# Maximum over pairs for the norms' floor, and the Newton step of the norms on GpSimd

## The chip, the cores and the metric

The kernel runs on one core of a Trainium2 chip. The metric is device time in microseconds for one execution. The core's engines are TensorE (PE; its weight loads are PEld), VectorE (DVE), ScalarE (ACT), GpSimd (POOL) and SyncE (SP). Each runs its own list of instructions in order, and semaphores order them against each other.

## The reference, cut to what matters

The input `x` has 8 sequences of 256 tokens and 128 features. A modulated linear layer is followed by six transformer layers; behind them stand a recurrent cell over 256 steps and a quantised output layer. The change concerns the attention of the six layers, where each head's query and key are normalised before the rotary embedding:

```python
def l2norm(t):
    return t / jnp.maximum(jnp.linalg.norm(t, axis=-1, keepdims=True), 1e-12)
...
q = l2norm(q) * qs
k = l2norm(k) * ksc
q = q * cos * scale + rotate_half(q) * sin * scale
k = k * cos * inv + rotate_half(k) * sin * inv
out = local_attention(q, k, v)     # windows of 32 tokens, QK_SCALE = 8
```

There are 16 heads of 64 features. The kernel rotates first and multiplies with the reciprocal norm afterwards, which is the same since the norm is one number per token and head.

## The kernel before, in words

The 8 sequences are split into two groups of four, the 256 tokens into four chunks of 64. One unit is a layer, a chunk and a group: 6 x 4 x 2 = 48 units. In a unit the 128 partitions hold 4 sequences x 32 tokens, and the two windows of the chunk give four tiles of keys and queries: K0, Q0, K1, Q1 (numbered t = 0 to 3), each of 128 x 1024 (16 heads x 64). Two loops run over the layers and, within a layer, over the chunks, with two units written out in the loop's body. The list of an engine interleaves by hand the `head` of unit n (projections, norms, rotary, scores) with the `tail` of unit n-1 (second softmax, attention output, output projection, layer norm, feed-forward). An engine that comes to a wait holds everything written behind it.

One tile t goes through the engines as follows:

- PE projects it into PSUM (`project`, L366). ScalarE squares it into `sq` (`squares`, L641).
- VectorE (`rope`) multiplies the PSUM tile with the two tables (L830, L831), sums the squares of each head (L835), and clamps the 16 sums from below (L837).
- GpSimd adds the two rotary products (L326), as soon as L831 has ended.
- ScalarE takes a logarithm and an exponential of the 16 sums (`norms`, L645 and L647), which gives a first value `r0` of the reciprocal norm. VectorE refines it by one Newton step of three instructions (`newton`, L842, L844, L847).
- GpSimd multiplies the rotated tile with the result (L331). PE transposes it (`turn`, L377) and ScalarE copies it out of PSUM (L667, L677, L688, L700).

VectorE's order around this is: rope 0; sums of the old unit's second softmax (L876, L878); Newton 0; rope 1; transposition of the old probabilities (L884); Newton 1; rope 2; Newton 2; transposition of the attention output (L918); rope 3; the residual sum (L924) and two copies with the token shift (L736); Newton 3; layer norm. GpSimd's order is: add 0, scale 0, the product of the old unit's probabilities with their reciprocal sums (L316), add 1, scale 1, add 2, scale 2, add 3, scale 3, and L316 for the new unit's first window. On PE the output projection (L494) follows turn 2, and turn 3 stands among the scores behind the mean (L501) and the variance (L506). On ScalarE the norms of tile 2 stand ahead of the copies of V1 and Q0 (L675, L677), and PE's projection of Q1 waits for the copy of Q0.

Of the kernel before, what the change touches and what calls it, by code (L numbers as in the profile page):

```python
# [21 lines left out]
ALU = mybir.AluOpType  # L22
# [6 lines left out]
P = 128  # L29
# [47 lines left out]
def build(nc, xT, condT, w_cond, wq, wk, wv, scales, wo, w1, w2, smalls, w_cell, b_cell, w_out, b_out,  # L77
          tables, masks, ident, outT):
    with ExitStack() as ctx:
# [3 lines left out]
        def sem(name):  # L83
# [34 lines left out]
        rot2 = sb("rot2", [P, 2, 1024])  # L118
        ss = sb("ss", [P, 4, HEADS])
# [89 lines left out]
        def after(n):  # L209

            return n + 1 + CREDIT
# [82 lines left out]
        def _(pool):  # L294
# [9 lines left out]
            pool.memset(consts[:, 0:1], float(10 * np.log(2.0)))  # L304
# [14 lines left out]

            def iteration(head, tail):  # L320
                for t in range(4):
                    buf = t % 2
                    if head:
                        n = unit(*head)
                        pool.wait_ge(s["rope_" + kq[t]], after(n))
                        pool.tensor_tensor(rot[:, buf, :], rot[:, buf, :], rot2[:, buf, :],  # L326
                                           ALU.add).then_inc(s["add_" + kq[t]], 1)

                        pool.wait_ge(s["norm_" + kq[t]], after(n))
                        pool.wait_ge(s["add_" + kq[t]], after(n))  # L330
                        pool.tensor_tensor(kv_order(rot[:, buf, :]), kv_order(rot[:, buf, :]),  # L331
                                           rn[:, t, :].unsqueeze(2).broadcast_to([P, HEADS, DH]),
                                           ALU.mult).then_inc(s["scaled_" + kq[t]], 1)
                    if tail and t == 0:
                        normalise(1, unit(*tail))
                if head:
                    normalise(0, n)
# [284 lines left out]
        def _(act):  # L622
# [27 lines left out]
            def iteration(head, tail):  # L650
# [7 lines left out]
                if tail:  # L658
                    act.wait_ge(s["sub1"], after(tn))
                    act.activation(prob[:, 1], prob[:, 1], ACT.Exp, scale=8.0).then_inc(s["exp1"], 1)  # L660
# [37 lines left out]
                if head:  # L698
# [4 lines left out]
                    act.activation(prob[:, 0], prob[:, 0], ACT.Exp, scale=8.0).then_inc(s["exp0"], 1)  # L703
# [29 lines left out]
        def _(dve):  # L733
# [85 lines left out]
            def rope(t, n, c):  # L819
# [15 lines left out]
                dve.tensor_reduce(ss[:, t, :], kv_order(sq[:, buf, :]), AX.X, ALU.add).then_inc(s["ss_" + kq[t]], 1)  # L835
                dve.wait_ge(s["ss_" + kq[t]], after(n))
                dve.tensor_scalar(ss[:, t, :], ss[:, t, :], 1e-24, None, ALU.max).then_inc(s["ssc_" + kq[t]], 1)  # L837

            def newton(t, n):

                dve.wait_ge(s["ex_" + kq[t]], after(n))
                dve.tensor_tensor(rr[:, t, :], r0[:, t, :], r0[:, t, :], ALU.mult).then_inc(s["n1_" + kq[t]], 1)  # L842
                dve.wait_ge(s["n1_" + kq[t]], after(n))
                dve.scalar_tensor_tensor(rr[:, t, :], rr[:, t, :], -0.5, ss[:, t, :], ALU.mult,  # L844
                                         ALU.mult).then_inc(s["n2_" + kq[t]], 1)
                dve.wait_ge(s["n2_" + kq[t]], after(n))
                dve.scalar_tensor_tensor(rn[:, t, :], rr[:, t, :], 1.5, r0[:, t, :], ALU.add,  # L847
                                         ALU.mult).then_inc(s["norm_" + kq[t]], 1)
# [38 lines left out]
            def iteration(head, tail):  # L887
# [12 lines left out]
                if head:  # L900
                    newton(0, n)
                    if starts:
                        make_tables(l, 0, 0, 2, "tables_Q")
                    rope(1, n, c)
                if tail:
                    turn_probs(1, tn)
                if head:
                    newton(1, n)
                    rope(2, n, c)
                    newton(2, n)  # L910
# [18 lines left out]
                if head:  # L929
                    newton(3, n)  # L930
# [158 lines left out]
```

## Time and profile before

| what | value |
|---|---|
| median of three runs | 2781.74 us (2772.82 to 2795.56) |
| span of the profiled execution | 2778.8 us |
| PE busy | 2257.2 us, 81% |
| DVE busy | 2027.1 us, 73% |
| ACT busy | 962.3 us, 35% |
| POOL busy | 1005.0 us, 36% |
| chain that ended last, by engine | DVE 44%, PE 28%, ACT 15%, issue 13% |
| mean granted clock of TensorE | 0.948 |

The profile shows one execution. Its own time outside of the trace isn't given; its span lies 2.9 us under the median of the runs. A busy share is an average over stages with different limits. The chain that ended last is followed back from the last instruction, at each step to what released it; "issue" is time in which the engine waited for nothing that the profile shows. The 48 units lie between 32 and about 2340 us; the rest of the span, behind them, is the recurrent cell.

### The profile page before, as it was taken

Reading aid. Unit: us, or ns where it says so; the run is one execution under the profiler, and the core shown is the slowest. Engines: PE = TensorE matmul, PEld = TensorE weight load, DVE = VectorE, ACT = ScalarE, POOL = GpSimd, SP = SyncE. Lnnn points to the kernel's source line nnn. Section 1 sums busy time; section 2 is a strip of 40 time slices with the busy share of each in tenths; the row PEclk is TensorE's granted clock in tenths of the full one; section 3 lists DMA queues with packets and bytes.
Section 4 is the critical chain, followed back from the end, with each engine's and each line's share of the span. In section 5 each row is a group of like instructions: output and inputs, shape, how many; then the busy total and the mean of one; then the engine's idle time right before and its main releaser. Section 6 shows DMA issues by size and latency. Waiting matters only on the chain.

```text
span 2778.8 us, 97689 instructions
## 1 busy us (share of the span) xinstructions
PE 2257.2 (81%) x43915; PEld 1413.7 (51%) x43915; DVE 2027.1 (73%) x3602; ACT 962.3 (35%) x1608; POOL 1005.0 (36%) x497
## 2 busy tenths in 40 slices
PE   4887888887878878788878788787788786999997
PEld 2554555555555545555555555455555554455554
DVE  5887788888878787888888788877888884332333
ACT  2334343434434433434343343434343442111110
POOL 3443434343434444343534344443434341000000
PEclk8999999999999999999999999999999998997998
DMA  2000011000001000110000110001100000000000
GB/s 78 25 25 25 25 48 42 25 26 25 32 34 42 25 25 25 48 41 25 26 25 27 39 42 25 25 25 48 41 25 26 25 18 24 1 4 1 4 5 4
DMA packets 23319, 76.82 MB, mean 28 GB/s; under 512 B 3697, under 2 KB 6002, under 8 KB 22642
## 3 DMA queue, kind: packets, MB, share of 16 engines
q10 hardware_dynamic: 13824, 50.34, 4.5%
q1 hardware_dynamic: 9074, 19.96, 2.1%
q8 instruction: 375, 6.14, 1.0%
q14 instruction: 46, 0.38, 0.0%
HBM read 18.91 MB, written 1.05 MB: 7 GB/s over the span
## 4 chain that ended last, share of the span: by engine, by line
DVE 44%; PE 28%; ACT 15%; issue 13%; DVEq 1%; ACTq 0%; DMA 0%; SPq 0%; POOL 0%
PE pair L366 8%; DVE rot L831 8%; DVE ss L835 6%; PE att L575 5%; DVE ss L837 5%; DVE rot L830 5%; ACT sq L641 4%; DVE mx L867 3%; PE pair L525 2%; ACT L625 2%; DVE prob L870 2%; DVE sm L876 2%; PE pair L580 2%; PE pair L377 2%; PE att L412 2%
## 5 line engine op out<-in xcount | busy, mean ns | idle before, releaser
L366 PE MATMUL pair<-wqkv_s,xs 128*128 128x512 f32 x1152 | 621.7, 649 | 141.4 <-ACT qT L677 67.6
L326 POOL TENSOR_TENSOR rot<-rot 128x1024 f32<-128x1024 f32 x192 | 452.2, 2355 | 716.2 <-DVE rot L831 716.2
L331 POOL TENSOR_TENSOR rot<-rot,rn 128x1024 f32<-128x1024 f32 x192 | 369.6, 1925 | 269.0 <-DVE rn L847 269.0
L412 PEld LDWEIGHTS att<-v,probT 32*32 32x32 f32 x24576 | 301.5, 104 | 193.9 <-issue 190.7
L366 PEld LDWEIGHTS pair<-wqkv_s,xs 128*128 128x128 f32 x1152 | 228.7, 209 | 305.9 <-issue 196.7
L412 PE MATMUL att<-v,probT 32*32 32x64 f32 x24576 | 363.8, 221 | 5.5 <-issue 5.4
L830 DVE TENSOR_TENSOR rot<-pair,tab 128x1024 f32<-128x1024 f32 x192 | 234.0, 1219 | 169.0 <-ACT sq L641 163.7
L641 ACT ACTIVATE sq<-pair 128x1024 f32<-128x1024 f32 x192 | 196.6, 1024 | 391.9 <-PE pair L366 391.8
L316 POOL TENSOR_TENSOR prob<-prob,rs 128x1024 f32<-128x1024 f32 x96 | 182.6, 1902 | 330.6 <-DVE rs L878 330.6
L377 PE MATMUL pair<-id_f,rot 128*128 128x128 f32 x1536 | 205.4, 277 | 60.9 <-DVE rot L831 55.0
L377 PEld LDWEIGHTS pair<-id_f,rot 128*128 128x128 f32 x1536 | 174.5, 142 | 133.1 <-POOL rot L331 100.7
L645 ACT ACTIVATE lg<-ss 128x16 f32<-128x16 f32 x192 | 41.0, 214 | 580.9 <-DVE ss L837 580.9
L1006 DVE SCALAR_TENSOR_TENSOR kept_part<-gates,hist 128x8 f32<-128x8 f32 x256 | 42.9, 168 | 261.7 <-ACT gates L728 255.5
L494 PE MATMUL pair<-oT,wo_s 128*128 128x256 f32 x768 | 181.9, 391 | 63.0 <-ACT kT L688 50.1
L831 DVE TENSOR_TENSOR rot<-pair,tab 128x1024 f32<-128x1024 f32 x192 | 233.1, 1214 | 0.0
L835 DVE TENSOR_REDUCE ss<-sq 128x16 f32<-128x1024 f32 x192 | 231.8, 1208 | 0.0
L580 PE MATMUL pair<-mask,id_b 128*128 128x512 bf16 x768 | 225.3, 405 | 0.0
L575 PEld LDWEIGHTS att<-hist,cellh 128*128 128x128 f32 x1024 | 148.7, 205 | 137.1 <-DVE hist L1009 129.5
L837 DVE TENSOR_SCALAR ss<-ss 128x16 f32<-128x16 f32 x192 | 207.1, 1078 | 6.7
L494 PEld LDWEIGHTS pair<-oT,wo_s 128*128 128x128 f32 x768 | 144.5, 193 | 92.6 <-ACT kT L688 51.5
L575 PE MATMUL att<-hist,cellh 128*128 128x8 f32 x1024 | 161.7, 267 | 25.2 <-DVE hist L1009 12.2
L728 ACT ACTIVATE gates<-att 128x16 f32<-128x16 f32 x256 | 47.1, 184 | 357.1 <-PE att L575 357.1
(125 smaller groups left out, 3072.9 us busy)
## 6 DMA issues: line engine op xcount, KB each, us to landing
kT<-kT ACTq DMA_DIRECT2D x48, 512.0 KB, 3.7
v<-v ACTq DMA_DIRECT2D x48, 512.0 KB, 2.9
wqkv_s<-wv SPq DMA_DIRECT2D x6, 512.0 KB, 5.0
wqkv_s<-wk SPq DMA_DIRECT2D x6, 512.0 KB, 5.8
wqkv_s<-wq SPq DMA_DIRECT2D x6, 512.0 KB, 3.8
wo_s<-wo SPq DMA_DIRECT2D x6, 512.0 KB, 3.5
w_s<-w SPq DMA_DIRECT2D x6, 341.0 KB, 3.9
w_s<-w SPq DMA_DIRECT2D x6, 192.0 KB, 3.7
```

The costliest lines, as they stand in the source:

```text
L326: pool.tensor_tensor(rot[:, buf, :], rot[:, buf, :], rot2[:, buf, :], ALU.add).then_inc(s["add_" + kq[t]], 1)
L331: pool.tensor_tensor(kv_order(rot[:, buf, :]), kv_order(rot[:, buf, :]), rn[:, t, :].unsqueeze(2).broadcast_to([P, HEADS, DH]), ALU.mult). ...
L366: mm = pe.matmul(pair[:, par, 512 * half:512 * half + 512], xs[:, w].rearrange("p b i -> p (b i)"), wqkv_s[:, col + 512 * half:col + 512 * ...
L377: mm = pe.transpose(pair[:, par, 128 * hp:128 * hp + 128], rot[:, t % 2, 128 * hp:128 * hp + 128], id_f[:])
L412: mm = pe.matmul(att[32 * row:32 * row + 32, b, 64 * (4 * w + q):64 * (4 * w + q) + 64], probT[32 * b:32 * b + 32, w, r, hp, half, :], v[t ...
L494: mm = pe.matmul(bank_y, wo_s[:, k, :], oT[:, :, :, k // 2, k % 2, :].rearrange("p b w i -> p (b w) i"), start=(k == 0), stop=(k == 7))
L575: mm = pe.matmul(att[:, blk, cols[half]:cols[half] + B], cellh[:, D * half:D * half + D], hist[:, t, :], start=False, stop=True, skip_grou ...
L641: act.activation(sq[:, t % 2, :], pair[:, PAIR_OF[t], :], ACT.Square).then_inc(s["sq_" + kq[t]], 1)
L830: dve.tensor_tensor(kv_order(rot[:, buf, :]), src, table(kind), ALU.mult)
L831: dve.tensor_tensor(rot2[:, buf, :].rearrange("p (h q x) -> p h q x", q=2, x=DH // 2)[:, :, ::-1, :], src.rearrange("p h (q x) -> p h q x" ...
L835: dve.tensor_reduce(ss[:, t, :], kv_order(sq[:, buf, :]), AX.X, ALU.add).then_inc(s["ss_" + kq[t]], 1)
L837: dve.tensor_scalar(ss[:, t, :], ss[:, t, :], 1e-24, None, ALU.max).then_inc(s["ssc_" + kq[t]], 1)
```

## The change

The sums of squares are written to every second place of a new tile `ss_floor`, whose other places hold 1e-24 from the start; the clamp becomes a reduction by maximum over each pair, from 128x32 to 128x16. It now waits for the Newton step of the same tile in the unit before. The Newton step leaves VectorE and is written on GpSimd as four `tensor_tensor` instructions, between the add and the scaling of the tile. So that it needs no constant factor, the start value is taken smaller by the square root of two (9.5 ln 2 in place of 10 ln 2), the step is (1.5 - s r r) r, and the exponential of the scores has the scale 16 in place of 8.

```diff
+        ss_floor = sb("ss_floor", [P, 4, HEADS, 2])
+        three_halves = sb("three_halves", [P, HEADS])
...
-            pool.memset(consts[:, 0:1], float(10 * np.log(2.0)))
+            pool.memset(ss_floor[:], 1e-24)
+            pool.memset(three_halves[:], 1.5)
+            pool.memset(consts[:, 0:1], float(9.5 * np.log(2.0)))
...
+            def newton(t, n):
+
+                pool.wait_ge(s["ex_" + kq[t]], after(n))
+                pool.tensor_tensor(rr[:, t, :], r0[:, t, :], r0[:, t, :], ALU.mult).then_inc(s["n1_" + kq[t]], 1)
+                pool.wait_ge(s["n1_" + kq[t]], after(n))
+                pool.tensor_tensor(rr[:, t, :], rr[:, t, :], ss[:, t, :], ALU.mult).then_inc(s["n2_" + kq[t]], 1)
+                pool.wait_ge(s["n2_" + kq[t]], after(n))
+                pool.tensor_tensor(rr[:, t, :], three_halves[:], rr[:, t, :], ALU.subtract).then_inc(s["n3_" + kq[t]], 1)
+                pool.wait_ge(s["n3_" + kq[t]], after(n))
+                pool.tensor_tensor(rn[:, t, :], rr[:, t, :], r0[:, t, :], ALU.mult).then_inc(s["norm_" + kq[t]], 1)
...
+                        newton(t, n)
                         pool.wait_ge(s["norm_" + kq[t]], after(n))
...
-                    act.activation(prob[:, 1], prob[:, 1], ACT.Exp, scale=8.0).then_inc(s["exp1"], 1)
+                    act.activation(prob[:, 1], prob[:, 1], ACT.Exp, scale=16.0).then_inc(s["exp1"], 1)
...
-                dve.tensor_reduce(ss[:, t, :], kv_order(sq[:, buf, :]), AX.X, ALU.add).then_inc(s["ss_" + kq[t]], 1)
+                dve.tensor_reduce(ss_floor[:, t, :, 0], kv_order(sq[:, buf, :]), AX.X,
+                                  ALU.add).then_inc(s["ss_" + kq[t]], 1)
                 dve.wait_ge(s["ss_" + kq[t]], after(n))
-                dve.tensor_scalar(ss[:, t, :], ss[:, t, :], 1e-24, None, ALU.max).then_inc(s["ssc_" + kq[t]], 1)
...
+                dve.wait_ge(s["norm_" + kq[t]], n + CREDIT)
+                dve.tensor_reduce(ss[:, t, :], ss_floor[:, t], AX.X, ALU.max).then_inc(s["ssc_" + kq[t]], 1)
...
-                    newton(0, n)
...
-                    newton(1, n)
                     rope(2, n, c)
-                    newton(2, n)
...
-                if head:
-                    newton(3, n)
```

## Rows read from the trace of the kernel before

**Rows 1.** Page: the chain that ended last, shares of the span by line.
```profile
PE pair L366 8%; DVE rot L831 8%; DVE ss L835 6%; PE att L575 5%; DVE ss L837 5%; DVE rot L830 5%; ACT sq L641 4%; DVE mx L867 3%; PE pair L525 2%; ACT L625 2%; DVE prob L870 2%; DVE sm L876 2%; PE pair L580 2%; PE pair L377 2%; PE att L412 2%
```

**Rows 2.** Tile `ss`: duration in ns min/median/max, first and last start.
```profile
L835 DVE TENSOR_REDUCE ss<-sq x192: 1195/1209/1212, 34.0 to 2298.1; 128x16 f32<-128x1024 f32 x192
L837 DVE TENSOR_SCALAR ss<-ss x192: 174/1303/1320, 35.3 to 2299.3; 128x16 f32<-128x16 f32 x192
```

**Rows 3.** Timeline of unit 21, tiles 0 and 1: start us, us, engine, line [idle before].
```profile
1031.76 2.35 POOL L326 TENSOR_TENSOR rot<-rot 128x1024 f32<-128x1024 f32 x1 [7.24 <-DVE rot L831]
...
1032.84 1.30 DVE L837 TENSOR_SCALAR ss<-ss 128x16 f32<-128x16 f32 x1
...
1034.42 0.31 ACT L647 ACTIVATE r<-lg,consts 128x16 f32<-128x16 f32 x1
...
1035.82 0.18 DVE L847 SCALAR_TENSOR_TENSOR rn<-rr,r 128x16 f32<-128x16 f32 x1
...
1036.08 1.90 POOL L331 TENSOR_TENSOR rot<-rot,rn 128x1024 f32<-128x1024 f32 x1 [1.97 <-DVE rn L847]
...
1036.23 1.12 PE L366 MATMUL pair<-wqkv_s,xs 128*128 128x512 f32 x2 [0.24 <-ACT v L665]
...
1037.94 1.90 POOL L316 TENSOR_TENSOR prob<-prob,rs 128x1024 f32<-128x1024 f32 x1
...
1038.41 1.06 PE L377 MATMUL pair<-id_f,rot 128*128 128x128 f32 x8 [1.05 <-DVE rot L831]
...
1039.42 0.45 DVE L837 TENSOR_SCALAR ss<-ss 128x16 f32<-128x16 f32 x1
```

**Rows 4.** Groups by line and form: busy us, mean ns | idle before.
```profile
L777 DVE TENSOR_REDUCE qa<-wq_s 128x4 f32<-128x128 f32 x1 | 0.3, 277 | 0.0
...
L300 POOL MEMSET edge<- 128x8 f32 x1 | 0.1, 105 | 0.0
```

**Rows 5.** Waits: us in total, times, longest us.
```profile
PE pair L377 <- DVE rot L831: 55.0, 48, 1.5
```

**Rows 6.** Timeline of the same unit, tile 2.
```profile
1045.05 2.35 POOL L326 TENSOR_TENSOR rot<-rot 128x1024 f32<-128x1024 f32 x1 [0.46 <-DVE rot L831]
...
1046.67 1.04 PE L377 MATMUL pair<-id_f,rot 128*128 128x128 f32 x8
...
1047.47 0.22 ACT L645 ACTIVATE lg<-ss 128x16 f32<-128x16 f32 x1 [4.89 <-DVE ss L837]
...
1048.84 1.01 ACT L677 ACTIVATE qT<-pair 128x1024 f32<-128x1024 f32 x1
...
1049.90 1.98 PE L366 MATMUL pair<-wqkv_s,xs 128*128 128x512 f32 x4 [1.32 <-ACT qT L677]
```

**Rows 7.** Timeline of the same unit, tile 3 and the residual sum.
```profile
1053.92 3.72 PE L494 MATMUL pair<-oT,wo_s 128*128 128x256 f32 x16 [1.15 <-ACT kT L688]
...
1055.42 2.36 POOL L326 TENSOR_TENSOR rot<-rot 128x1024 f32<-128x1024 f32 x1 [4.79 <-DVE rot L831]
...
1057.81 0.43 DVE L924 TENSOR_TENSOR x<-pair,x 128x256 f32 x1
...
1058.27 0.59 DVE L736 TENSOR_SCALAR xs<-x 64x256 f32 x2
...
1059.56 1.90 POOL L331 TENSOR_TENSOR rot<-rot,rn 128x1024 f32<-128x1024 f32 x1 [1.79 <-DVE rn L847]
```

**Rows 8.** Timeline: the copies that gather unit 21's tokens.
```profile
1022.61 1.90 POOL L316 TENSOR_TENSOR prob<-prob,rs 128x1024 f32<-128x1024 f32 x1 [6.78 <-DVE rs L878]
...
1024.00 0.96 DVE L736 TENSOR_SCALAR xs<-x 64x256 f32 x2
```

**Rows 9.** Stretch at the loop's edge: PE, PEld, DVE, ACT, POOL busy, PEclk, DMA.
```profile
1070.00:1079.00 9.00, 6.48 (x13) 3.16 (x13) 4.82 (x8) 1.70 (x3) 0.14 (x1) 0.62 0.06 21
```

**Rows 10.** Timeline: the first projections of unit 21 and of unit 22.
```profile
1025.54 1.89 PE L366 MATMUL pair<-wqkv_s,xs 128*128 128x512 f32 x4
...
1073.84 5.98 PE L366 MATMUL pair<-wqkv_s,xs 128*128 128x512 f32 x8 [2.52 <-issue]
```

More of the change, by code:

```diff
@@ L702, in iteration @@
                     act.wait_ge(s["sub0"], after(n))
-                    act.activation(prob[:, 0], prob[:, 0], ACT.Exp, scale=8.0).then_inc(s["exp0"], 1)
+                    act.activation(prob[:, 0], prob[:, 0], ACT.Exp, scale=16.0).then_inc(s["exp0"], 1)
                 if tail:
@@ L834, in rope @@
                                   ALU.mult).then_inc(s["rope_" + kq[t]], 1)
-                dve.tensor_reduce(ss[:, t, :], kv_order(sq[:, buf, :]), AX.X, ALU.add).then_inc(s["ss_" + kq[t]], 1)
+                dve.tensor_reduce(ss_floor[:, t, :, 0], kv_order(sq[:, buf, :]), AX.X,
+                                  ALU.add).then_inc(s["ss_" + kq[t]], 1)
                 dve.wait_ge(s["ss_" + kq[t]], after(n))
-                dve.tensor_scalar(ss[:, t, :], ss[:, t, :], 1e-24, None, ALU.max).then_inc(s["ssc_" + kq[t]], 1)
[L839 to L848, printed above, removed]
+                dve.wait_ge(s["norm_" + kq[t]], n + CREDIT)
+                dve.tensor_reduce(ss[:, t, :], ss_floor[:, t], AX.X, ALU.max).then_inc(s["ssc_" + kq[t]], 1)
             def tokens(c, g, n):
```

2 rows, old and new, of the table names are left out of this document.

## Prediction

> **What bounds the kernel now.** I first read the chain that ended last, by line [rows 1]. It passes through four engines in turn, so no engine is the limit by itself: what counts is who is late at each hand-over. One entry looks wrong for what it does: the clamp L837, which touches 16 elements per partition, holds 5% of the span, some 139 us. Next the view of the tile `ss` [rows 2]: the big reduction in front (L835, 1024 elements) takes 1195 to 1212 ns in all 192 cases, while the clamp takes 174 ns at best and 1303 ns as median. The timeline tells why. In the first tile of a unit GpSimd's add runs from 1031.76 to 1034.11; the clamp starts at 1032.84 and ends at 1034.14, when the add ends [rows 3]. In the second tile it starts at 1039.42, ends at 1039.87, and GpSimd's product before it ended at 1039.84 [rows 3]. So the clamp waits until GpSimd has finished the instruction that it is in, and some 1.1 us of its 1.3 are a wait. The reduction L835 runs beside the same add and never waits.
>
> There are 48 units of four tiles (192 clamps). I cut a unit at the starts of its ropes and ask for each stretch what the change frees and what is late next. All times are of unit 21 (counted from 0).
>
> **The clamp becomes a maximum over pairs.** It is a `tensor_reduce` of 32 elements. The nearest rows are 277 ns for a reduction of 128 elements [rows 4] and 174 ns for the undisturbed clamp [rows 2]; I take 0.19 us, near the lower, as it has 32. That it doesn't wait for GpSimd I take from L835. So each clamp on the path gives up to 1.30 - 0.19 = 1.11 us; its added wait, for the Newton step of the unit before, has long been met and I charge 0.04. What is left is 1.07 us.
>
> **Newton goes to GpSimd.** Three VectorE instructions leave, of 0.18 us each by the last of them, which ends at 1036.00 in the first tile [rows 3]. Four GpSimd instructions come, each waiting for the one before, between a tile's add and its scaling; behind them in GpSimd's queue stand that scaling and, in the first tile, the product with the old unit's probabilities; PE's turn of the tile waits for the scaling. No row shows so small a GpSimd operation with two inputs. The nearest is a memset of 8 elements, 105 ns [rows 4], one stream where these have three (two read, one written): from 0.105 to three times that plus 16 elements at the add's 2.3 ns each (2.35 us for 1024) [rows 3], 0.36. The hand-over I take from L847 (ends 1036.00) to GpSimd's scaling (starts 1036.08), 0.08 [rows 3]. Four steps are then 0.74 to 1.76 us. I take 1.1 (0.2 + 0.08 a step), nearer the memset, as the count of elements is small.
>
> **First to third rope.** The clamp of tile 0 ends 1.1 earlier, the logarithm and exponential behind it too: they end at 1034.73 now [rows 3], at 1033.6 then, before the add does (1034.11). Newton runs to 1035.2, the scaling (1.90) to 1037.1 instead of 1037.98. The second rope starts 1.5 earlier on VectorE (1.1 and some 0.4 of the three instructions). PE's turn of the tile stands at 1038.41 and waited 1.05 us for that rope; PE's work before it ended at 1036.23 + 1.12 = 1037.35 [rows 3]. So the turn moves to 1037.4 and PE is late next, not GpSimd (0.25 us of cover, gone at a Newton step of 1.35). What follows is PE's program and the squares, up to the third rope: all of it moves by the same amount. The view of waits sums exactly this wait over the 48 units: 55.0 us [rows 5]. **Term 1: -55.**
>
> **Third to fourth rope.** ScalarE sat idle 4.89 us until the clamp of tile 2, then does two small steps, the V copy and the Q copy, which releases the last projection at 1049.90 [rows 6]. All of it can move by 1.07: the Q copy from 1048.84 to 1047.77, just behind PE's turn that it also needs (1046.67 + 1.04 = 1047.71) [rows 6]. **Term 2: -1.07 x 48 = -51.** GpSimd's load there: the product with the probabilities ends at 1039.0, the second tile's add, Newton and scaling at 1044.4, the third tile's add (due at 1045.05 - 1.05 = 1044.0 [rows 6]) at 1046.7, Newton at 1047.8, scaling at 1049.7. PE wants it behind the last projection, at 1051.88 - 2.12 = 1049.8 [rows 6]. It is just in time; each tenth that Newton takes longer counts three times from here on, since three tiles' steps lie in this queue.
>
> **Fourth rope to the next unit.** The fourth clamp's 1.1 us buys little: the residual sum L924 started at 1057.81, but also needs the output projection, which ends at 1053.92 + 3.72 = 1057.64 [rows 7]. That gives 0.13. Against it: the two copies L736 behind the sum, 0.59 us together [rows 7], are of the kind that waits for GpSimd. The same two in another place took 0.96, started at 1024.00 with GpSimd busy until 1022.61 + 1.90 = 1024.51 [rows 8]. Before, GpSimd was idle then: the add ended at 1057.78 and the scaling started at 1059.56, since VectorE did Newton only behind the copies [rows 7]. Now Newton and the scaling run there. With four steps from 1057.8 to 1058.9 the copies (1058.14 to 1058.74) fall among Newton's steps and each waits for part of one, 0.14 on average. **Term 3: (2 x 0.14 - 0.13) x 48 = +7.** From the layer norm on nothing moves: Newton for tile 3 was hidden behind PE's mean, and the last turn stands behind the variance in PE's order. Outside the 48 units (start, recurrent cell) nothing changes. ScalarE's doubled scale, the new constants and two memsets at the start cost nothing.
>
> **Sum.** -55 - 51 + 7 = -99 us. The profiled execution has a span of 2778.8 us, 2.9 under the median of the runs, 2781.74, which also holds what lies around it: 2781.7 - 99 = 2683 us.
>
> **Rivals.** (a) *Newton on GpSimd is long and its scaling overtakes the copies.* If the four steps take 1.4 us or more, the third tile's scaling is late by three times the excess, the last turn, the output projection and the sum with it, while the fourth tile's scaling is late by only one: it then starts ahead of the second copy, which is held for its 1.9 us, and mean, variance and all behind wait. At the upper bound, 1.76: term 1 falls to 0.7 a unit, term 2 stays 1.07, the sum is 1.45 late and the copies end 3.2 late: +1.4 x 48 = +69, 2850 us. For it: nothing shows these operations, and the cover is 0.25 us. Against: the memset's 105 ns, and that GpSimd let the waiting clamp in between two queued instructions of its own (1039.42) [rows 3]. It is the case on the other side. The Trainium skill speaks against the change here: its page "GPSIMD Engine Reference", section 4.1, keeps elementwise work on VectorE, and section 3.1 gives 4497 ns for a GpSimd add of 2048. By that figure and the add's row a step is an estimate of 0.25 us plus the hand-over, 1.3 for four, and the sum would be near 2712, inside the forecast's own spread; no row shows it for 16 elements.
>
> (b) *The maximum over pairs waits for GpSimd too.* Then Newton starts 0.5 after the add's end, the second rope is only 0.5 earlier, and of all terms some 0.45 a unit is left: 2781.7 - 22 = 2760. Against it stand the 192 reductions that never waited.
>
> (c) *The clock.* At a loop's edge PE idled 2.52 us, and in the stretch from 1070 to 1079 the granted clock averaged 0.62, between its two levels, 1.2 and 2.4 GHz [rows 9, 10]. There eight matmuls took 5.98 us; at the other edge of this pair of units four of them took 1.89 [rows 10], so 5.98 - 2 x 1.89 = 2.2 us hang on the clock. Of 48 units 24 end at such an edge; the change doesn't shorten the idle time there, but shifts it. If half of them change side it is 26 us, either way. This widens the range, no more.
>
> **How the numbers follow.** Forecast 0.76, (a) 0.16 (three quarters of it slower, the rest, at steps around 1.4, near no change), (b) 0.08. The forecast's own spread: at the low end term 3 is -6 (cheap steps, copies that never wait) and the clock gives 26, 2781.7 - 55 - 51 - 6 - 26 = 2644; at the high end steps of 1.35 cost 3 x 0.25 x 48 = 36 more and the clock 26, 2745. The range reaches on to (b), 2644 to 2765, and leaves (a) out. The three runs before differ by 23 us, so about 1% is what a measurement here can tell from no change. Faster by over 1% (under 2754) 0.75, within 1% 0.13, slower 0.12.
>
> **What would show it.** In the changed profile: L837's successor at 0.2 us in all 192 cases; the wait of PE's first turn for the second rope gone; ScalarE's wait for the clamp in the third tile shorter by 1.1; L924 waiting for PE's output projection; the copies behind it not over 0.9 us together; the four small GpSimd steps 1.1 us from add to scaling. The prediction is wrong if the steps take over 1.4, if a copy shows close to 2 us, or if the pair maximum shows 1.3.

## The result, and the profile after

The changed kernel takes 2671.39 us (median of four runs, 2667.12 to 2674.59) beside 2778.64 us for the kernel before in the same series (2772.82 to 2795.56). The ratio is 0.9597, 95% interval 0.9544 to 0.9651: faster by 107 us. Predicted were 2683 us, with a range of 2644 to 2765. The profiled execution after took 2667.12 us and has a span of 2665.3 us, so 1.8 us lie outside the span; against the span before, 2778.8 us, it is 113.5 us shorter.

The page of the changed kernel: the chain that ended last, by engine and by line.

```profile
PE 41%; DVE 22%; ACT 14%; issue 12%; POOL 10%; DVEq 1%; DMA 0%; SPq 0%; ACTq 0%; POOLq 0%
PE pair L382 12%; PE pair L510 7%; PE att L591 6%; PE att L428 4%; POOL rot L341 4%; PE pair L393 4%; POOL rot L347 3%; DVE mx L875 3%; DVE rot L847 3%; PE pair L541 3%; ACT L641 2%; DVE prob L878 2%; POOL prob L320 2%; ACT kT L704 2%; ACT sq L657 2%
```

VectorE's share of the chain fell from 44% to 22%, and the clamp, 5% before [rows 1], is gone from it. PE leads the chain now, and GpSimd, which had no entry worth naming, holds 10%.

The views of the tiles `ss` and `rr` after (ns min/median/max, first and last start in us), beside [rows 2]:

```profile
L856 DVE TENSOR_REDUCE ss<-ss_floor x192: 185/186/189, 34.1 to 2203.2; 128x16 f32<-128x32 f32 x192
...
L327 POOL TENSOR_TENSOR rr<-r x192: 207/217/944, 35.3 to 2204.5; 128x16 f32<-128x16 f32 x192
L329 POOL TENSOR_TENSOR rr<-rr,ss x192: 222/223/921, 35.8 to 2204.7; 128x16 f32<-128x16 f32 x192
L331 POOL TENSOR_TENSOR rr<-three_halves,rr x192: 222/223/350, 36.1 to 2205.0; 128x16 f32<-128x16 f32 x192
L333 POOL TENSOR_TENSOR rn<-rr,r x192: 222/223/375, 36.4 to 2205.3; 128x16 f32<-128x16 f32 x192
```

The maximum over pairs takes 185 to 189 ns in all 192 cases: it never waits for GpSimd. The maxima of 944 and 921 ns on L327 and L329 stand out; they come back below.

The timeline of one unit after, the answer to [rows 3, 6, 7] (start us, us, engine, line, [idle before <-releaser]). It is unit 22, the first of the two in the loop's body, where the rows of before show unit 21, the second; the tiles go through the engines in the same order in both:

```profile
1036.83 2.36 POOL L341 TENSOR_TENSOR rot<-rot 128x1024 f32<-128x1024 f32 x1 [11.05 <-DVE rot L847]
1037.91 0.19 DVE L856 TENSOR_REDUCE ss<-ss_floor 128x16 f32<-128x32 f32 x1
...
1039.13 0.23 POOL L327 TENSOR_TENSOR rr<-r 128x16 f32<-128x16 f32 x1
1039.44 0.22 POOL L329 TENSOR_TENSOR rr<-rr,ss 128x16 f32<-128x16 f32 x1
...
1040.04 0.22 POOL L333 TENSOR_TENSOR rn<-rr,r 128x16 f32<-128x16 f32 x1
1040.34 1.90 POOL L347 TENSOR_TENSOR rot<-rot,rn 128x1024 f32<-128x1024 f32 x1
1041.30 1.12 PE L382 MATMUL pair<-wqkv_s,xs 128*128 128x512 f32 x2 [0.24 <-ACT v L681]
1042.30 1.09 PE L393 MATMUL pair<-id_f,rot 128*128 128x128 f32 x8
...
1048.96 1.21 DVE L851 TENSOR_REDUCE ss_floor<-sq 128x16 f32<-128x1024 f32 x1
1049.44 2.36 POOL L341 TENSOR_TENSOR rot<-rot 128x1024 f32<-128x1024 f32 x1
...
1052.96 1.90 POOL L347 TENSOR_TENSOR rot<-rot,rn 128x1024 f32<-128x1024 f32 x1
1052.98 1.98 PE L382 MATMUL pair<-wqkv_s,xs 128*128 128x512 f32 x4 [0.24 <-ACT qT L693]
1054.91 0.85 PEld L393 LDWEIGHTS pair<-id_f,rot 128*128 128x128 f32 x8 [0.77 <-POOL rot L347]
1054.91 1.09 PE L393 MATMUL pair<-id_f,rot 128*128 128x128 f32 x8
...
1061.02 0.42 DVE L929 TENSOR_TENSOR x<-pair,x 128x256 f32 x1 [1.16 <-PE pair L510]
1061.48 0.59 DVE L752 TENSOR_SCALAR xs<-x 64x256 f32 x2
...
1062.23 1.90 POOL L347 TENSOR_TENSOR rot<-rot,rn 128x1024 f32<-128x1024 f32 x1
```

Four things are to be seen. The maximum over pairs (1037.91) ends at 1038.10, in the middle of GpSimd's add. Each Newton step takes 0.22 us and the next starts 0.30 after it, so four cost 1.2 us. PE's first turn (1042.30) follows its projection without a wait. And GpSimd has no slack left: its third add starts at 1049.44, when the scaling before it ends, 0.4 us after its own products (the reduction L851, next on VectorE, had started at 1048.96), and the third scaling ends at 1054.86, just before PE's last projection does (1052.98 + 1.98 = 1054.96).

The waits after (us in total, times, longest us):

```profile
PE pair L393 <- DVE rot L847: 1.6, 1, 1.6
...
PE pair L393 <- POOL rot L347: 13.3, 8, 5.1
...
DVE x L929 <- PE pair L510: 75.5, 48, 5.5
```

The first is what [rows 5] became: 55.0 us in 48 waits, now one of 1.6. The second says that PE's turns wait for GpSimd's scaling in 8 places only. The third is new as a regular wait: the residual sum stands ready and waits for the output projection in all 48 units, as forecast.

**Where the time went.** The first and last start of the first rotary product (four for each unit) and of one step of the recurrent cell cut the span into parts. The kernel before:

```profile
L830 DVE TENSOR_TENSOR rot<-pair,tab x192: 1183/1225/1227, 31.8 to 2295.8; 128x1024 f32<-128x1024 f32 x192
...
L1006 DVE SCALAR_TENSOR_TENSOR kept_part<-gates,hist x256: 157/168/169, 2362.3 to 2761.3; 128x8 f32<-128x8 f32 x128
...
32.00:2296.00 2264.00, 1826.12 (x41087) 1165.81 (x41086) 1841.52 (x2667) 892.36 (x1322) 992.46 (x476) 0.96 0.08 30
...
2362.00:2761.00 399.00, 373.84 (x1917) 207.72 (x1916) 133.71 (x831) 50.74 (x258) 0.00 (x0) 0.92 0.01 3
```

The changed kernel (the last two lines of each fence are stretches: length, busy time of PE, PEld, DVE, ACT and POOL, granted clock, DMA share, GB/s):

```profile
L846 DVE TENSOR_TENSOR rot<-pair,tab x192: 1160/1224/1226, 30.6 to 2199.7; 128x1024 f32<-128x1024 f32 x192
...
L1009 DVE SCALAR_TENSOR_TENSOR kept_part<-gates,hist x256: 157/168/169, 2266.6 to 2647.7; 128x8 f32<-128x8 f32 x128
...
31.00:2200.00 2169.00, 1798.62 (x40711) 1171.27 (x41086) 1546.73 (x2094) 902.59 (x1322) 1159.73 (x1240) 0.96 0.09 32
...
2266.00:2648.00 382.00, 355.28 (x1884) 195.35 (x1920) 133.76 (x834) 50.98 (x259) 0.00 (x0) 0.98 0.01 3
```

From first to last rope 2264.0 us became 2169.1, at the same granted clock of 0.96: 94.9 us, which is the change's own work (forecast: 99). The cell, from 2362.3 to 2761.3 before, took 399.0 us and takes 381.1 now. Its code is not touched; its granted clock was 0.92 and is 0.98. So 17.9 us of the 113.5 are the clock of a stretch that the change doesn't enter. The rest is 1.2 us ahead of the first rope, and half a microsecond the other way.

I cut each unit at its rope starts, as the prediction did, and summed over the 48 units (47 for the last part):

| part | before, us | after, us | difference | forecast |
|---|---|---|---|---|
| first to third rope | 644.7 | 585.5 | -59.2 | -55 |
| third to fourth rope | 509.4 | 456.8 | -52.6 | -51 |
| fourth rope to the next unit's first | 1109.9 | 1126.8 | +16.9 | +7 |

In a second profile of the changed kernel (e8_after_again, below) the three parts are 585.5, 458.1 and 1132.6 us: the last one differs by 5.8 us between two executions of one kernel.

### The profile page after: what moved, and what is told of

The parts are those of the page before. It is cut to its first block, busy times and chain, and to the rows that moved or that the text cites. A ratio compares the mean times of both kernels' runs of the same rounds, so it can differ in the third digit from the quotient of the medians.

```text
span 2665.3 us, 97664 instructions
## 1 busy us (share of the span) xinstructions
PE 2212.5 (83%) x43500; PEld 1407.8 (53%) x43915; DVE 1730.6 (65%) x3026; ACT 972.6 (36%) x1608; POOL 1173.3 (44%) x1267
## 4 chain that ended last, share of the span: by engine, by line
PE 41%; DVE 22%; ACT 14%; issue 12%; POOL 10%; DVEq 1%; DMA 0%; SPq 0%; ACTq 0%; POOLq 0%
PE pair L382 12%; PE pair L510 7%; PE att L591 6%; PE att L428 4%; POOL rot L341 4%; PE pair L393 4%; POOL rot L347 3%; DVE mx L875 3%; DVE rot L847 3%; PE pair L541 3%; ACT L641 2%; DVE prob L878 2%; POOL prob L320 2%; ACT kT L704 2%; ACT sq L657 2%
## 5 line engine op out<-in xcount | busy, mean ns | idle before, releaser
L851 DVE TENSOR_REDUCE ss_floor<-sq 128x16 f32<-128x1024 f32 x192 | 231.8, 1208 | 0.0
L393 PE MATMUL pair<-id_f,rot 128*128 128x128 f32 x1536 | 210.3, 281 | 22.9 <-POOL rot L347 13.3
L591 PEld LDWEIGHTS att<-hist,cellh 128*128 128x128 f32 x1024 | 138.7, 194 | 137.1 <-DVE hist L1012 130.0
L596 PE MATMUL pair<-mask,id_b 128*128 128x512 bf16 x731 | 206.7, 384 | 2.4 <-issue 0.2
L923 DVE STREAM_TRANSPOSE oT<-att 128x512 f32<-128x512 f32 x192 | 120.4, 684 | 112.4 <-PE att L428 112.2
L591 PE MATMUL att<-hist,cellh 128*128 128x8 f32 x1024 | 156.6, 261 | 24.4 <-DVE hist L1012 9.8
L541 PE MATMUL pair<-hh,w_s 128*128 128x256 f32 (+1 forms) x288 | 100.8, 502 | 86.3 <-DVE hh L949 86.3
```

Source lines behind the costliest of these rows:

```text
L393: mm = pe.transpose(pair[:, par, 128 * hp:128 * hp + 128], rot[:, t % 2, 128 * hp:128 * hp + 128], id_f[:])
L591: mm = pe.matmul(att[:, blk, cols[half]:cols[half] + B], cellh[:, D * half:D * half + D], hist[:, t, :], start=False, stop=True, skip_grou ...
L851: dve.tensor_reduce(ss_floor[:, t, :, 0], kv_order(sq[:, buf, :]), AX.X, ALU.add).then_inc(s["ss_" + kq[t]], 1)
```

## The experiments

The theory: the gain is the clamp's wait for GpSimd, and the Newton step on GpSimd only gives and takes small change. Rivals: the gain needs both edits, since Newton's three instructions leave VectorE; any clamp but the old one would do; or Newton on GpSimd costs and hides some of what the maximum brings. A second question is term 3, and a third the cell. Each ratio is against runs of the kernel before on the same chip. The diffs leave out the declarations of new tiles and semaphores.

**The maximum alone (e1_max_only).** On the kernel before; Newton stays on VectorE.

```diff
-                dve.tensor_reduce(ss[:, t, :], kv_order(sq[:, buf, :]), AX.X, ALU.add).then_inc(s["ss_" + kq[t]], 1)
+                dve.tensor_reduce(ss_floor[:, t, :, 0], kv_order(sq[:, buf, :]), AX.X,
+                                  ALU.add).then_inc(s["ss_" + kq[t]], 1)
                 dve.wait_ge(s["ss_" + kq[t]], after(n))
-                dve.tensor_scalar(ss[:, t, :], ss[:, t, :], 1e-24, None, ALU.max).then_inc(s["ssc_" + kq[t]], 1)
+                dve.tensor_reduce(ss[:, t, :], ss_floor[:, t], AX.X, ALU.max).then_inc(s["ssc_" + kq[t]], 1)
```

> The kernel before with the pair maximum alone; Newton stays on VectorE with its three instructions. Theory: the gain is the clamp's wait for GpSimd's add, and Newton's move gave nothing of its own. Then the first turn still moves by 1.0 us and the fourth rope by 1.07, Newton 1 on VectorE still ends before the third tile's squares do, and the copies behind the residual sum stay undisturbed: some 2.1 us a unit, -100 us, 2670 to 2685, as fast as the changed kernel within 1%. Rival: VectorE's load is what counts (its busy time fell by 296 us, of which the clamp is 171): then only some 60% of the gain, near 2715.

2699.1 us (2684.86 to 2704.63), ratio 0.9689 (0.9632 to 0.9746). The parts of the units are 592.6, 458.1 and 1125.0, together 2175.7 us; the changed kernel has 2169.1, the kernel before 2264.0. So 88 of the 95 us in the units come with the maximum alone, and against the second profile of the changed kernel (2176.3 us) all of them. The tiles `ss` and `rr` of this run:

```profile
L840 DVE TENSOR_REDUCE ss<-ss_floor x192: 185/186/189, 34.2 to 2210.0; 128x16 f32<-128x32 f32 x192
...
L845 DVE TENSOR_TENSOR rr<-r x192: 109/488/1082, 35.0 to 2212.4; 128x16 f32<-128x16 f32 x192
```

The wait has moved on to Newton's first step (L845, 109 ns at best, 488 as median), which is a product of two SBUF operands; but there it stands behind the logarithm and exponential, near the end of GpSimd's add, and costs less. The time lies above what was expected because of the cell, which took 401.5 us here and 381.1 in the changed kernel.

**Newton alone (e2_newton_only).** The changed kernel with the old clamp put back.

```diff
-                dve.tensor_reduce(ss_floor[:, t, :, 0], kv_order(sq[:, buf, :]), AX.X,
-                                  ALU.add).then_inc(s["ss_" + kq[t]], 1)
-                dve.wait_ge(s["ss_" + kq[t]], after(n))
-
                 dve.wait_ge(s["norm_" + kq[t]], n + CREDIT)
-                dve.tensor_reduce(ss[:, t, :], ss_floor[:, t], AX.X, ALU.max).then_inc(s["ssc_" + kq[t]], 1)
+                dve.tensor_reduce(ss[:, t, :], kv_order(sq[:, buf, :]), AX.X, ALU.add).then_inc(s["ss_" + kq[t]], 1)
+                dve.wait_ge(s["ss_" + kq[t]], after(n))
+                dve.tensor_scalar(ss[:, t, :], ss[:, t, :], 1e-24, None, ALU.max).then_inc(s["ssc_" + kq[t]], 1)
```

> The kernel before with Newton on GpSimd alone; the clamp stays a tensor_scalar that waits for the add. Theory: the second rope starts 0.5 earlier, but Newton starts only 0.6 after the add's end, GpSimd's queue (1.2 us more in each of three tiles) makes the third add late, and the third clamp waits for that later add: gains and losses cancel, 2760 to 2800. Rival (VectorE's load counts): some 40% of the gain, near 2735.

2783.97 us (ten runs), ratio 1.0013 (0.9972 to 1.0055): no difference in time. The parts are 622.5, 519.7 and 1111.1: 22 us won before the third rope, 10 lost behind it, as GpSimd has more to do and the clamp has to let it finish. The 10.7 us that remain in the units (2253.3 against 2264.0) don't show in this profile's time, since its cell took 409.9 us, 10.9 more than before:

```profile
L852 DVE TENSOR_SCALAR ss<-ss x192: 689/1303/2222, 35.5 to 2288.8; 128x16 f32<-128x16 f32 x192
```

**Another clamp (e3_tt_max).** The kernel before, with the clamp as a `tensor_tensor` maximum against a constant tile.

```diff
-                dve.tensor_scalar(ss[:, t, :], ss[:, t, :], 1e-24, None, ALU.max).then_inc(s["ssc_" + kq[t]], 1)
+                dve.tensor_tensor(ss[:, t, :], ss[:, t, :], ss_floor[:], ALU.max).then_inc(s["ssc_" + kq[t]], 1)
```

> The kernel before with the clamp as a tensor_tensor maximum against a constant tile of 16 elements: as short as the pair maximum, but with two inputs in SBUF. Theory: which form of instruction waits for GpSimd is what matters; the square r0*r0 of the kernel before, of this form, showed up to 1083 ns beside an add, so this one waits as the clamp did, 1.3 us as median, and the time stays 2770 to 2795. Rival: only the clamp's form waits; then 0.17 us and 2670 to 2685.

2785.51 us (ten runs), ratio 0.9994 (0.9952 to 1.0036).

```profile
L839 DVE TENSOR_TENSOR ss<-ss,ss_floor x192: 174/1303/1316, 34.9 to 2298.4; 128x16 f32<-128x16 f32 x192
```

The same 1303 ns as the old clamp [rows 2]. So it is the form of the operation that matters: a reduction doesn't wait, a `tensor_scalar` or a `tensor_tensor` on SBUF does. The Trainium skill, page "SBUF — State Buffer", section "SBUF: two separate sides", calls the port pair that VectorE shares with GpSimd an exclusive lock, held for the whole instruction, and names two kinds of VectorE work that need it: a two-port mode, and two SBUF inputs against a GpSimd operation that reads SBUF. The traces agree: the two forms that wait do so until GpSimd's instruction ends, and 192 of 192 reductions don't. Whether the `tensor_scalar` ran in a two-port mode no trace here shows.

**No Newton at all (e5_no_newton).** The changed kernel without the Newton step; the scaling reads `r0`, and the two constants are the old ones.

```diff
-                        newton(t, n)
-                        pool.wait_ge(s["norm_" + kq[t]], after(n))
+                        pool.wait_ge(s["ex_" + kq[t]], after(n))
...
-                                           rn[:, t, :].unsqueeze(2).broadcast_to([P, HEADS, DH]),
+                                           r0[:, t, :].unsqueeze(2).broadcast_to([P, HEADS, DH]),
```

> The changed kernel without the Newton step: the scaling uses the first value of the reciprocal norm as it is (that part of the computation is left out). Theory: behind the first scaling PE is late next anyway, and the rest of GpSimd's queue is just in time: only the 0.1 us by which the residual sum is late, the copies' short waits and part of what the first units of a layer lost come back, -5 to -20 us, 2651 to 2667. Rival: GpSimd has become the bound (10% of the chain), and 4 x 0.3 us in three tiles in a row are on the path: -58 us or more, under 2615.

2733.84 us (2727.75 to 2749.52), ratio 0.9838 (0.9784 to 0.9892). Less work, and 62 us slower than the changed kernel: the expectation fell. The parts are 590.9, 455.1 and 1181.4: of the 58.3 us that the units lose against the changed kernel, 54.6 are lost behind the fourth rope. The timeline there:

```profile
1034.81 2.35 POOL L330 TENSOR_TENSOR rot<-rot 128x1024 f32<-128x1024 f32 x1 [4.88 <-DVE rot L835]
...
1037.20 0.42 DVE L917 TENSOR_TENSOR x<-pair,x 128x256 f32 x1 [1.12 <-PE pair L498]
1037.30 1.90 POOL L335 TENSOR_TENSOR rot<-rot,r 128x1024 f32<-128x1024 f32 x1
...
1037.65 2.00 DVE L740 TENSOR_SCALAR xs<-x 64x256 f32 x2
```

The scaling starts right behind the add, ahead of the two copies, which are of the waiting form: 2.00 us instead of 0.59, over 0.9 in 47 of 47 units. It is the mechanism of rival (a), brought about from the other side. In the changed kernel Newton's small steps are the gap through which the copies pass; the copies there end at 1062.07, 0.16 us before the scaling.

**The gap alone (e7_no_newton_gap).** As the last one (no Newton step), but the fourth scaling waits until the copies are done.

```diff
+                        if t == 3 and tail:
+                            pool.wait_ge(s["xs1_ready"], after(unit(*tail)))
                         pool.wait_ge(s["ex_" + kq[t]], after(n))
```

> The kernel without Newton (the scaling uses the first value as it is) and with one more wait: GpSimd's fourth scaling waits until the two copies behind the residual sum are done. Theory: without Newton that scaling started 0.05 us behind the add and ahead of the copies, which waited for it, 2.0 to 2.1 us in place of 0.6; kept behind them, 1.5 us in each of 47 units come back, 2655 to 2668. Rival: the loss without Newton came from elsewhere (the clock): near 2734 again.

2660.15 us (2653.95 to 2677.75), ratio 0.9557 (0.9538 to 0.9576). The third part falls from 1181.4 to 1110.2, no pair of copies takes over 0.9 us, and the scaling starts behind the copies:

```profile
1004.51 0.59 DVE L742 TENSOR_SCALAR xs<-x 64x256 f32 x2
1005.18 1.90 POOL L337 TENSOR_TENSOR rot<-rot,r 128x1024 f32<-128x1024 f32 x1 [1.16 <-DVE xs L742]
```

By the medians one wait of GpSimd is worth 74 us, which settles the cause of the run before it. It also bounds what is left of Newton's price on GpSimd: 2154.8 us in the units without it (588.8 + 455.8 + 1110.2), 2169.1 and 2176.3 in the two profiles with it, so 14 to 22 us.

**Two more steps (e4_six_steps).** The changed kernel with two more small products ahead of Newton's, so that the sequence takes 1.8 us.

```diff
                 pool.wait_ge(s["ex_" + kq[t]], after(n))
+                pool.tensor_tensor(pad[:, t, :], r0[:, t, :], r0[:, t, :], ALU.mult).then_inc(s["p1_" + kq[t]], 1)
+                pool.wait_ge(s["p1_" + kq[t]], after(n))
+                pool.tensor_tensor(pad[:, t, :], pad[:, t, :], r0[:, t, :], ALU.mult).then_inc(s["p2_" + kq[t]], 1)
+                pool.wait_ge(s["p2_" + kq[t]], after(n))
```

> The changed kernel with two more GpSimd steps of 16 elements in each tile's Newton (six of 0.3 us, 1.8 in all; what they compute is not used). Theory: GpSimd has no cover left: the first turn, which GpSimd and PE reach within 0.1 us of each other now, is 0.5 late, the residual sum another 1.3, and the fourth tile's scaling then starts ahead of the copies, which wait 1.7 more: 3.5 us a unit, 2835; without that overtaking 1.8 us a unit, 2757. Rival: PE and ScalarE set the pace and GpSimd has 1 us to spare in each tile: 2671 to 2685.

2849.94 us (2840.18 to 2862.83), ratio 1.0242 (1.0206 to 1.0278): 179 us for 0.6 us in each tile. Parts 613.9, 459.7 and 1260.6. GpSimd indeed has no cover left. The path of rival (a), copies that are overtaken and take over 0.9 us, is seen in 17 of the 42 units that are not a layer's first; in the other 25 something else happens. Here are unit 20, with the stretch of its output projection, and, from 934.67 on, unit 18:

```profile
1032.34 1.09 PE L398 MATMUL pair<-id_f,rot 128*128 128x128 f32 x8 [1.14 <-POOL rot L352]
...
1034.54 5.34 PE L515 MATMUL pair<-oT,wo_s 128*128 128x256 f32 x16 [1.11 <-ACT kT L709]
...
1034.60:1039.80 5.20, 5.20 (x16) 4.25 (x18) 1.47 (x3) 0.52 (x2) 4.50 (x8) 0.69 0.01 3
...
934.67 3.72 PE L515 MATMUL pair<-oT,wo_s 128*128 128x256 f32 x16 [1.11 <-ACT kT L709]
...
939.03 2.20 DVE L757 TENSOR_SCALAR xs<-x 64x256 f32 x2
```

In both, PE's turn waits 1.14 us for the scaling and PE then idles its usual 1.11 for the copy of K1. In unit 20 the projection that follows takes 5.34 us where it took 3.72 [rows 7]: the clock granted in it is 0.69, between its two levels of 1.2 and 2.4 GHz. The residual sum comes 7.67 us after the fourth rope instead of 4.94, and the copies pass. In unit 18 the projection takes its 3.72 us and the sum comes after 6.05, but the scaling is ahead of the copies, which take 2.20. Each of the 42 units shows one or the other, at nearly the same price: where no loop's edge follows, fourth rope to next unit is 25.0 us with the slow projection and 25.4 with the overtaken copies (medians of 11 and 7 units), where the changed kernel has 22.0 or 22.9. Why the clock falls in one unit and not in the next is not shown.

**Newton split (e6_split).** The changed kernel with Newton of tiles 2 and 3 back on VectorE, where there is room.

```diff
-                        newton(t, n)
+                        if t < 2:
+                            newton(t, n)
...
                     rope(2, n, c)
+                    newton(2, n)
...
+                if head:
+                    newton(3, n)
```

> The changed kernel with Newton for tiles 2 and 3 back on VectorE (three instructions, behind the third rope and behind the copies), tiles 0 and 1 on GpSimd. Theory: what the changed kernel lost lies at tiles 2 and 3: the third tile's turn is no more late (residual sum 0.12 us earlier), the copies never wait: some 0.3 us a unit and part of what a layer's first unit lost, 10 to 25 us under the changed kernel, 2646 to 2662. Rival: the loss is elsewhere (PE's clock at the loop edges), and this is the same within 5 us.

2691.36 us (2686.18 to 2700.59), ratio 0.9676 (0.9653 to 0.9698): no gain over the changed kernel, against the expectation. Parts 585.6, 467.3 and 1122.9, 2175.8 together. The third part gains 4; the second loses 10, since in the first unit of a layer it takes 11.6 us instead of 9.5. The cell took 402.5 us.

**The table products.** The +10 of the last run and the maxima of L327 and L329 point at one place: in the first unit of each layer VectorE multiplies the layer's rotary tables (L829, 3.44 us) behind its third rope. Such a unit of the changed kernel:

```profile
406.02 3.44 DVE L829 TENSOR_TENSOR tab<-base_tab,sc_s 128x768 f32<-128x768 f32 x2
...
407.61 0.94 POOL L327 TENSOR_TENSOR rr<-r 128x16 f32<-128x16 f32 x1
...
408.62 0.92 POOL L329 TENSOR_TENSOR rr<-rr,ss 128x16 f32<-128x16 f32 x1
...
412.18 1.09 PE L393 MATMUL pair<-id_f,rot 128*128 128x128 f32 x8 [1.35 <-POOL rot L347]
...
414.58 5.38 PE L510 MATMUL pair<-oT,wo_s 128*128 128x256 f32 x16 [1.31 <-ACT kT L704]
...
414.60:419.50 4.90, 4.90 (x15) 4.03 (x16) 0.98 (x2) 0.52 (x2) 4.59 (x6) 0.65 0.01 3
```

The two products hold up GpSimd and are held up themselves: the first takes 2.45 of the 3.44 us, since GpSimd's add lasts until 407.65; in e9, below, where GpSimd is idle, one takes 0.95. Then it is GpSimd that waits: Newton's first two steps take 0.94 and 0.92 us, the scaling and PE's turn are 1.35 late, and the output projection takes 5.38 us, at a granted clock of 0.65 in the stretch shown. It does so in three of the five first units of layers that have a unit before them; in the other two, behind the same waits, it ran at full clock, and in the second profile it is slow in all five. In these five the third part takes 25.1, 25.1, 24.4, 26.1 and 24.3 us; before it was 22.7, 21.7, 23.7, 22.7 and 21.7, 12.5 less in sum. To test it, the late table products were moved behind the maximum of the first softmax, in the changed kernel (e9_after_tables) and in the split one (e10_split_tables).

```diff
                     rope(2, n, c)
-                    if starts:
-
-                        make_tables(l, 0, 2, T // W, "more_Q")
-                        make_tables(l, 1, 2, T // W, "more_K")
...
                     softmax_start(0, n)
+                    if starts:
+                        make_tables(l, 0, 2, T // W, "more_Q")
+                        make_tables(l, 1, 2, T // W, "more_K")
                     softmax_sums(0, n)
```

> The changed kernel with the two late table products of a layer's first unit (VectorE, 768 elements, two inputs in SBUF) moved from behind the third rope to behind the first window's maximum and subtraction, where GpSimd is idle and VectorE waits 1.1 us for the exponential. Theory: in the five first units of a layer the products and Newton's steps on GpSimd hold each other up, the third turn is 1.3 late and PE's clock falls: 2.6 us in each stretch behind the fourth rope, of which 2 come back there, -10 us in the 48 units (from 2169 to 2176 down to some 2162). In time that is 2660 to 2668 if the cell stays as it is. Rival: the products cost in the new place what they cost in the old, no change.

> The same move of the table products, with Newton for tiles 2 and 3 on VectorE. Theory: without the products behind it VectorE's Newton for tile 2 no more delays the first units' third to fourth rope (11.6 there, 9.5 elsewhere): -10 us for these, and the 4 us by which the split is better elsewhere; the 48 units come to 2158 to 2164. The time depends on the cell's clock: 2660 if it is as with the changed kernel, 2680 if as with the split. Rival: the same 2176 in the units as the split before.

In the stretch it came out as the mechanism asks. The same projection in e9:

```profile
414.53 3.69 PE L510 MATMUL pair<-oT,wo_s 128*128 128x256 f32 x16 [1.31 <-ACT kT L704]
...
414.60:418.20 3.60, 3.60 (x16) 3.05 (x18) 2.37 (x3) 0.52 (x2) 2.47 (x2) 1.00 0.02 5
```

Full clock and 3.69 us; the five units take 22.8, 23.3, 22.8, 22.8 and 23.3, together 10.0 less than in the changed kernel, and the whole third part 1116.6 instead of 1126.8. The two units that had run at full clock before the move gained too (24.4 to 22.8 and 24.3 to 23.3), so the late turn costs something by itself, beside the clock. The units sum to 2159.6 us in e9 and 2158.7 in e10, 10 under the changed kernel. The time didn't follow: e9 took 2687.91 us (2673.16 to 2704.32, six runs), ratio 0.9655 (0.9615 to 0.9696), and e10 2675.22 us (2663.86 to 2688.77), ratio 0.9616 (0.9577 to 0.9655), between the 2660 and the 2680 that were expected for the cell's two states; its cell took 399.7 us. In e9's profiled execution (2703.20 us) the cell is why:

```profile
L1008 DVE SCALAR_TENSOR_TENSOR kept_part<-gates,hist x256: 159/168/169, 2258.2 to 2683.8; 128x8 f32<-128x8 f32 x128
...
2258.00:2684.00 426.00, 396.40 (x1882) 229.27 (x1917) 134.12 (x833) 50.60 (x259) 0.00 (x0) 0.84 0.01 2
```

425.6 us for the same 256 steps, at a granted clock of 0.84.

**The changed kernel again (e8_after_again).** The same kernel in a later series, to see whether the cell's better clock was a draw of one execution.

> The changed kernel once more, for its spread. In its first profile 18 us of the gain lay behind the last rope, mostly in the recurrent cell, which the change doesn't touch and in which the granted clock differed. Theory: that is a draw of each execution: this profile's stretch behind the last rope is anywhere from 465 to 495 us, the 48 units stay at 2169 +- 5, and the times spread over some 20 us, 2665 to 2690. Rival: the change itself puts the cell into the better state: 465 to 470 again.

2675.89 us (2671.23 to 2677.35), ratio 0.9619 (0.9604 to 0.9634), and the cell took 381.1 us again, to the tenth; the stretch behind the last rope is 465.6 us in both profiles, as the rival said. So not a draw of one execution. (The units took 2176.3 us, a little outside of the 2169 +- 5 expected.) But it isn't simply fixed by the program either: the runs of a kernel differ among themselves as their mean granted clock does. Those of e9 go from 2673.16 us at 0.947 to 2704.32 at 0.929, those of the kernel before on the same chip from 2771.54 at 0.953 to 2802.03 at 0.935: some 1.7 us for each thousandth, in both. The nine runs of the changed kernel lie between 0.942 and 0.950, the four with the maximum alone between 0.930 and 0.940. At its best, 2684.86 us at 0.940, that one is 7.5 us above the changed kernel's slowest, 2677.35 at 0.942, and 2 x 1.7 of these are clock. So at a like clock the two kernels are within some 4 us of each other, which is also what their units say (2175.7 us against 2169.1 and, in this second profile, 2176.3). Whether the higher clock belongs to the changed kernel, because of where its last unit ends, stays open: no run here changes the cell's clock alone.

## Why the prediction was right

**What was right.** The reading of the clamp: it waited for GpSimd, a reduction doesn't, and the maximum over pairs takes 186 ns where 190 were said. Term 1 was -55 and came as -59.2, by the mechanism named: the wait of PE's first turn for the second rope is gone, and PE is late next, with its turn directly behind the projection. Newton's four steps were put at 1.1 us between bounds of 0.74 and 1.76, and measure 1.2. (By the figure of the Trainium skill's page "GPSIMD Engine Reference", section 3.1, and the add's row the prediction's other estimate was 0.25 us for a step; 0.22 was measured.) That GpSimd would be "just in time" in the third tile was right to a tenth: its scaling ends at 1054.86 and PE is ready at 1054.96.

**What was right in part by luck.** Term 2 was -51 and came as -52.6. With the maximum alone (e1) the 42 units that are not a layer's first gain 45.1 us there, 1.07 each, just as said. In the changed kernel they gain only 38.3, so Newton on GpSimd takes some back. The near agreement comes from the layers' first units, which the prediction didn't treat apart: five of them gain 12.1 together, 2.4 each, since Newton no longer stands ahead of the table products on VectorE.

**What was mis-sized.** Term 3 was +7 and came as +16.9, and neither of its two parts was seen. The copies don't wait for Newton's steps: 0.59 us as before, over 0.9 in 3 of 47 units. The residual sum doesn't come 0.13 earlier behind the fourth rope but 0.12 later (4.94 us instead of 4.82, medians). Before, PE loaded the first weights of its turn while the projection still ran; now the loads wait for the scaling, 0.77 us by the timeline, and the turn ends 1.04 us behind the projection (1054.91 + 1.09 - 1054.96) instead of 0.89. That is 0.15 x 48 = 7, the size forecast, but for another reason. Outside of the five first units +4.4 were measured, and +7.9 in the second profile. Part of that is clock and not lateness: of 18 units with no loop's edge behind them, 4 had a slow last projection of the feed-forward before (2.0 to 2.9 us instead of 1.56), 9 and 10 have it in the two profiles after; among those with a fast one the part is 22.04 instead of 21.91. The other +12.5 (+14.8 in the second profile) go with the table products in those five units, which the prediction didn't list among VectorE's work: an instruction of VectorE that GpSimd has to wait for. e9 took 10 of them back.

**What was missed.** "Outside the 48 units nothing changes" holds for the work, not for the time: the cell ran 17.9 us shorter at a clock of 0.98 instead of 0.92. Without it the span would have come out 95.6 us shorter, a hair under the 99 forecast; with it, it is 113.5. The median of 2671 us is thus under the 2683 forecast because of a term that wasn't in the sum, and rival (c), the clock, had it only at the loops' edges. The runs show it in the cell and in two projections within a unit too.

**The rivals.** (b) is excluded by 192 cases of 192. (a) is borne out as far as it goes: 1.76 us of steps were said to give 2850 us, and six steps, 1.8 us, gave 2849.94. But the overtaken copies are seen in 17 of 42 units only; in the other 25 the output projection is slow instead, which (a) didn't foresee. That the second costs about what the first does, and so that the price came out this near, is luck. The overtaking also comes when the steps are too short (e5). And the change's second half is nearly free, not a gain: with Newton left on VectorE the units lose 7 us against one profile of the changed kernel and gain half a microsecond against the other.

## What to carry to other kernels

When a tiny VectorE instruction takes 1.3 us instead of 0.2 and ends when a GpSimd instruction ends, rewrite it in a form that doesn't wait (here a reduction) before moving work about; the test of one form against another is a row of the trace. When small work is moved to an engine that large instructions of the same queue surround, look not only at how long it takes but at what it lets through and what it meets: its removal cost 62 us here, by order alone, since one wait gave them back; two further steps cost 179, where their own time in three tiles, 1.8 us a unit, would be some 86. Before believing some 20 us of a gain in a kernel with a long serial stretch at the end, compare that stretch by itself, with its clock.

## What the runs showed of the hardware that was not expected

- A GpSimd `tensor_tensor` of 128x16 takes 0.22 us, and a chain of them through semaphores goes at 0.30 us a step.
- The wait between the two engines goes both ways: a GpSimd step of 0.22 us took 0.94 beside VectorE's table product. Between two queued GpSimd instructions a waiting VectorE instruction gets its turn, so a gap of small steps lets two copies pass that a single large instruction would hold for 2.00 us.
- Behind PE waits of 1 to 2.4 us the output projection ran now at the full granted clock, now at a lower one. Behind waits of 1.14 and 1.11 us with a turn of 1.09 between them (e4) it took 3.72 us at 1.00 in 17 of 42 units; in the other 25, five of them with a longer second wait, it took 5.2 to 5.4 at 0.68 to 0.71. Behind 1.31 alone (e9) it was never slow in five first units of layers, behind 1.35 and 1.31 (changed kernel) in three of five, behind 2.02 alone (kernel before) in one of five, behind 1.96 to 2.36 alone (e1 and e6) in ten of ten. What decides it is not shown.
- The same 256 steps of the cell took 381.1 us in both profiled executions of the changed kernel, 399.0 in that of the kernel before and 425.6 in e9's, with granted clocks of 0.98, 0.92 and 0.84; the other eight profiles lie between 382.8 (e5) and 409.9 (e2). What decides it was not found.
